# Six-layer decoder: layer 3's first expert pairs drained during layer 2's last normalisations, and half 1's gates two tiles later

## What was changed

On VectorE, pair 2 of tile 0 is drained inside the wait for the root of the first normalisation, pair 4 behind that normalisation's shift, and pair 6 inside the wait of the second. On ScalarE, tile 0's pairs 5 and 7 are scaled before the root of the second normalisation. On TensorE, the transposes of half 1's x come after pair 3 of tile 1 and its logits after pair 5. The logits' bank is bank 7 instead of one of 4 to 6. VectorE's part of half 1's logits moves from tile 1 (ahead of pair 4) to tile 2 (ahead of pair 6), and the gates from the end of tile 1 to tile 3 (ahead of pair 6). GpSimd waits with tile 0's additions for the second normalisation. The number of operations on data is the same.

```
-        self.refine(dve, step, src, eps)
+        self.refine(dve, step, src, eps, meanwhile)
...
         dve.tensor_scalar(var, self.mean_var[:, k, :, 1], eps, None, ALU.add).then_inc(self.variance_ready, 1)
+        if meanwhile is not None:
+            meanwhile()
         dve.wait_ge(self.root_ready, self.on_dve)
...
-        plan += ["logit1"] if g == 1 else []
...
-    ring.update(core.ring.plan(["gateT0", "x1", "gateT1", "out0"], (7,)))
+    ring.update(core.ring.plan(["gateT0", "x1", "logit1", "gateT1", "out0"], (7,)))
...
                 project(g, 0)
                 if g >= 3:
                     attend(g - 3)
-                if g == 1:
-                    turn_x(1)
                 project(g, 1)
...
                 if g >= 2:
                     score(g - 2)
+                project(g, 3)
+                if g == 1:
+                    turn_x(1)
+                for j in (4, 5):
+                    project(g, j)
                 if g == 1:
                     logits(1)
-                for j in (3, 4, 5):
-                    project(g, j)
...
+                scale_pair(g, 1)
                 if g == 1:
                     unit_of(1)
-                    move_x(1)
-                    round_x(1)
-                scale_pair(g, 1)
+                scale_pair(g, 3)
                 if g == 0:
                     core.norm.act(act, step)
                     two["leave"](1)
-                scale_pair(g, 3)
-                if g == 0:
-                    core.norm.act(act, step)
-                    two["finish"](1)
                 elif g == 1:
+                    move_x(1)
+                    round_x(1)
+                elif g == HT - 1:
                     rest_of(1)
                 if g >= 2:
                     prob_exp(g - 2)
                 scale_pair(g, 5)
                 scale_pair(g, 7)
+                if g == 0:
+                    core.norm.act(act, step)
+                    two["finish"](1)
...
             pool.wait_ge(scaled, PAIRS // 2 * (g + 1))
+            if g == 0:
+                pool.wait_ge(squares, 4)
...
                 add_pair(g, 0)
                 if g == 0:
-                    two["leave"](1)
+                    two["leave"](1, lambda: add_pair(0, 2))
+                    add_pair(0, 4)
+                    two["move"](1)
+                    two["finish"](1, lambda: add_pair(0, 6))
+                    unit_of(1)
+                    continue
                 add_pair(g, 2)
-                if g == 0:
-                    two["move"](1)
-                    two["finish"](1)
-                    unit_of(1)
                 if g >= 2:
                     maximum(g - 2)
-                if g == 1:
-                    logits(1)
                 add_pair(g, 4)
...
+                if g == HT - 2:
+                    logits(1)
+                elif g == HT - 1:
+                    gates(1)
                 add_pair(g, 6)
                 if g >= 2:
                     move_prob(g - 2)
-                if g == 1:
-                    gates(1)
```

More of the change, by code:

```diff
@@ L231, in dve, with shifts_of @@
                 ins.then_inc(ready, 1)
-    def shifts_of(self, dve, step, src, eps=1e-5):
-        self.refine(dve, step, src, eps)
+    def shifts_of(self, dve, step, src, eps=1e-5, meanwhile=None):
+        self.refine(dve, step, src, eps, meanwhile)
         k = (self.on_dve - 1) % 2
@@ L250, in apply, with refine @@
                            bias=self.shift[:, i:i + 1]).then_inc(self.applied, 1)
-    def refine(self, dve, step, src, eps):
+    def refine(self, dve, step, src, eps, meanwhile=None):
         k = self.on_dve % 2
@@ L1406, in norm_ff, with leave @@
             core.norm.dve(dve, step, xt[:, half(b)], h[:, half(b)], ready=h_ready)
-        def leave(b):
+        def leave(b, meanwhile=None):
             hb = half(b)
@@ L1419, in leave @@
             else:
-                core.norm.shifts_of(dve, step, xt[:, hb])
+                core.norm.shifts_of(dve, step, xt[:, hb], meanwhile=meanwhile)
         def move(b):
@@ L1428, in move, with finish @@
             step(dve.tensor_tensor(xt[:, hb], xt[:, hb], x_bias[:, hb], ALU.add))
-        def finish(b):
-            core.norm.shifts_of(dve, step, xt[:, half(b)])
+        def finish(b, meanwhile=None):
+            core.norm.shifts_of(dve, step, xt[:, half(b)], meanwhile=meanwhile)
             var, root = core.norm.last()
```

## The computation

```
x = layernorm(x + L0_attn(x));   x = layernorm(x + L0_xattn(x, ctx))     # layers 1, 2
x = layernorm(x + L0_ffn(x));    x = layernorm(x + L1_attn(x))           # layers 3, 4
x = layernorm(x + L1_xattn(x, ctx));  x = layernorm(x + L1_ffn(x))       # layers 5, 6

# end of layer 2 (L0_xattn): the feed-forward part, its norm, then the norm of the line above
xt = xt + gelu(h @ W1 + b1) @ W2 + b2
return layernorm(xt, g_norm_out, b_norm_out)

# layer 3 (L0_ffn): 16 experts, head width 64, two blocks of 512 tokens, causal
logits = normalize(x) @ normalize(sim_matrix) - sigmoid(gates)
gated  = relu(logits);  mask = gated > 0, or the two largest where none is
rw     = softmax(where(mask > 0, gated, -inf))
q = sum_e rw[e] * (x @ q_proj[e]);  k, v likewise
attn   = softmax(causal(q @ k.T / 8)) @ v
out    = sum_e rw[e] * (attn @ o_proj[e])
```

## Where the time went without the edit

| | before |
|---|---|
| time, median of 3 (us) | 615.49 (613.86 to 616.13) |
| profiled execution (us) | 602.51 |
| its span (us) | 600.7 |
| mean granted TensorE clock | 0.885 |
| TensorE busy | 470.5 us, 78% |
| VectorE busy | 439.9 us, 73% |
| ScalarE busy | 274.4 us, 46% |
| GpSimd busy | 248.6 us, 41% |
| layer 3's pairs | 222.5 to about 296 us of the span |

### Profiler output for the unedited kernel

How to read it: one execution, slowest core, us unless ns; L and a number is a source line. 1 busy time by engine, 2 the same in 40 slices (tenths; PEclk the granted TensorE clock), 3 DMA queues, 4 the chain that set the end, 5 groups by cost and what they waited for, 6 DMA issues and landing times. The chain is left out here.

```text
span 600.7 us, 12059 instructions
## 1 busy us (share of the span) xinstructions
PE 470.5 (78%) x4154; PEld 353.0 (59%) x4154; DVE 439.9 (73%) x1471; ACT 274.4 (46%) x677; POOL 248.6 (41%) x283
## 2 busy tenths in 40 slices
PE   3898629868559786799898999877689879689980
PEld 1565504545537654777694668765367745279970
DVE  4699889978946856765787999996578657237746
ACT  4599921220303254355502867552265513157732
POOL 3642694555736010555201533350275134516640
PEclk9979955688779966799999999989979989969996
DMA  8300030500000005704300000000563200151121
GB/s 236 122 2 2 1 113 30 169 9 1 1 1 0 2 0 139 142 2 84 60 1 0 1 2 2 1 2 3 189 289 102 48 0 30 59 141 46 49 83 59
DMA packets 27997, 33.37 MB, mean 56 GB/s; under 512 B 4961, under 2 KB 21073, under 8 KB 27426
## 3 DMA queue, kind: packets, MB, share of 16 engines
q1 hardware_dynamic: 26002, 29.13, 16.7%
q0 software_dynamic: 1504, 3.15, 1.6%
q10 hardware_dynamic: 432, 0.33, 0.3%
HBM read 26.44 MB, written 6.16 MB: 54 GB/s over the span
## 5 line engine op out<-in xcount | busy, mean ns | idle before, releaser
L2076 POOL TENSOR_TENSOR ea_scaled_rows<-ea_scaled_rows 128x768 f32<-128x768 f32 (+2 forms) x21 | 24.0, 1142 | 50.5 <-ACT ea_scaled_rows L1990 49.4
L3597 POOL DMA_INDIRECT em_results<-em_y_slot,slot_rows x31 | 29.7, 958 | 28.9 <-DVE em_y_slot L3724 28.3
L277 ACT ACTIVATE norm_log<-norm_var 128x4 f32<-128x4 f32 x20 | 4.1, 204 | 73.7 <-DVE norm_var L262 73.6
L3468 PE MATMUL banks<-em_slotT,em_weights 128*128 128x128 f32 x248 | 35.3, 289 | 2.6 <-ACT em_weights L3360 2.6
L3715 DVE SCALAR_TENSOR_TENSOR em_innerT<-banks,em_bias_of,em_soft 128x128 f32<-128x128 f32 x62 | 18.9, 347 | 23.3 <-ACT em_soft L3539 20.4
L3468 PEld LDWEIGHTS banks<-em_slotT,em_weights 128*128 128x128 f32 x248 | 32.5, 204 | 3.2 <-issue 3.2
L38 PE MATMUL banks<-ea_w_high,ea_x_high 128*128 128x384 f32 x64 | 27.4, 428 | 8.7 <-DVE ea_acc L2167 8.5
L1990 ACT ACTIVATE ea_scaled_rows<-banks,ea_gate 128x192 f32<-128x192 f32 x64 | 23.3, 418 | 18.7 <-PE banks L38 18.5
L2738 POOL TENSOR_TENSOR ga_to_end<-ga_cum 128x512 f32<-128x512 f32 x8 | 9.1, 1137 | 44.7 <-DVE ga_to_mid L2800 44.7
L3135 POOL TENSOR_TENSOR ca_prob<-ca_prob,ca_most 128x1232 f32<-128x1232 f32 x8 | 18.0, 2248 | 17.6 <-DVE ca_most L3188 17.6
L3539 ACT ACTIVATE em_soft<-banks,em_bias_of 128x128 f32<-128x128 f32 x62 | 19.4, 364 | 12.2 <-PE banks L3468 11.9
(11 more groups left out here) (509 smaller groups left out, 1515.7 us busy)
## 6 DMA issues: line engine op xcount, KB each, us to landing
em_up<-in_em_up SPq DMA_DIRECT2D x3, 1536.0 KB, 10.9
ea_wide<-ea_gates SPq DMA_DIRECT2D x4, 1024.0 KB, 11.5
em_down<-in_em_down SPq DMA_DIRECT2D x3, 768.0 KB, 12.3
em_slots<-slot_rows SPq DMA_DIRECT2D x1, 2108.0 KB, 9.8
w_qkv<-in_w_qkv SPq DMA_DIRECT2D x1, 1536.0 KB, 7.4
slot_rows<-em_slots SPq DMA_DIRECT2D x1, 1360.0 KB, 8.4
cos_half<-in_cos_half SPq DMA_DIRECT2D x1, 1024.0 KB, 6.8
sin_half<-in_sin_half SPq DMA_DIRECT2D x1, 1024.0 KB, 9.0
```

The lines of the kernel that those rows point to most:

```text
L2076: step(pool.tensor_tensor(scaled_rows[:, k, 0:n], scaled_rows[:, k, 0:n], scaled_rows[:, k, n:2 * n], ALU.add))
L3468: ins = pe.matmul(s.ps[:, k * P:(k + 1) * P], weights[:, n % NW, k // 2, k % 2 * P:(k % 2 + 1) * P], slotT[:, n], start=True, stop=True, s ...
L3597: pool.indirect_dma_start(core.results[:, :], bass.IndirectOffsetOnAxis(ap=slot_rows[:, s, P:P + 1].bitcast(U32), axis=0), y_slot[:, s % N ...
```

## Measured

New time over old: 1.0059, so slower.

The changed kernel takes 608.83 us (median of 29 runs, 605.59 to 614.84); the kernel before, measured beside it in as many, takes 607.86 us (602.45 to 617.1). The ratio is 1.0059, with a 95% interval of 1.0031 to 1.0087: slower by 0.6%, where 0.7% faster was forecast. The ratio leaves disturbed runs out, which is why it is larger than that of the two medians.

A forecast was written before the change was run, and what follows sets the result against it. The prediction took TensorE to be held by the PSUM banks that VectorE drains. Its terms, 2.0 + 0.9 + 0.5 + 3.5 + 1.0 - 3.5, gave 4.4 us less: 611.2 us, range 607.8 to 614.6.

The forecast's parts named there:

- tile 1 starts 2.0 us earlier: End of tile 0: pair 4 drains during the apply, not behind the second normalisation; tile 1 starts at about 235.3, not 237.31.
- pair 7 gains nothing: Tile 0: pair 6 starts about 1.2 us earlier, but pair 7 gains nothing, as it waits for ScalarE, behind the apply.
- the 0.86 us wait for ScalarE's copy of the gates goes: TensorE's 0.86 us wait for the gate copy goes, since the transposes of x come after pair 3; counted as 0.9.
- the 3.53 us behind the gates in tile 2 go: Tile 2: the gates' wait of 3.53 us goes, counted as 3.5, with the half clock behind it, about 1.0.
- the 2 us allowed: Tile 3: half 1's gates, now ahead of pair 6, cost TensorE 2 us of new waits.
- the logits cost 1 us of new waits: Tile 2: half 1's logits, about 3 us of VectorE ahead of pair 6, cost 1 us; TensorE can run about 2.3 ahead.
- 0.5 us of clock is given back: Tiles 2 and 3: besides the new waits behind logits and gates, 0.5 us is lost to the clock.
- all of it is passed on: Behind layer 3: the whole 4.4 us gain reaches the total, since layer 4 needs layer 3's last rows.
- The forecast's strongest case for slower: Tile 3: gates meet GpSimd's additions, hold pairs for 5 us; clock 0.50 through tiles 2 to 4; 616.5 us; slower: chance 0.08.

## Looking back

### Why the prediction was wrong

The forecast was 4.4 us less. It came out 0.6% more by the ratio, 1.0 us by the medians (608.83 against 607.86). The median lies inside the range of 607.8 to 614.6 only because that range was set around an earlier level of the kernel before, 615.49 us from three runs; the direction was wrong.

The main cause of the loss: the logits of the second half were put on VectorE ahead of tile 2's pair 6. Both that pair's bank and the copy that tile 0's attention needs wait behind them, TensorE idles 3.57 us, and tile 3 then runs largely at half clock. (Tile g is the g-th 128 tokens of layer 3; their experts go in pairs 0 to 7, each pair in one of four PSUM banks in turn.) Tiles 2 and 3 together take 20.21 us against 11.99, which is 8.2 us and eats up the 7.5 us won in tiles 0 and 1 (24.06 against 31.52). With the logits moved behind that pair and that copy, and nothing else, layer 3 took 85.6 and 88.5 us in two traces against 91.0, and the median on the same chip was 3.07 us lower (606.51 against 609.58); the ratio to the kernel before fell from 1.010 to 1.002. Tiles 2 and 3 then took 17.1 and 17.8 us: this gives back 2.5 to 3.1 of the 8.2, and a wait of 2.5 to 2.9 us is left in tile 3. (The 85.6 also hold 2.3 us less in tile 1, ahead of what was moved, where the clock was higher in that trace.) That takes away most of the loss and does not bring the forecast gain: layer 3 was then shorter than in the kernel before (85.6 and 88.5 us against 90.1 and 89.7), but the stretch behind it took 124.2 and 123.5 us, and the kernel was not faster.

Point by point:

- Forecast: tile 1 starts 2.0 us earlier, as pair 4 of tile 0 is drained during the first normalisation. The size held by luck. Tile 1's first drain came 14.23 us after tile 0's, against 16.16: 1.93 less. TensorE itself began tile 1 8.65 us after tile 0's first drain, against 14.80, which is 6.15 earlier (232.06 and 237.31 us of the spans): the forecast said that pair 7 gains nothing, since it overlooked that ScalarE now scales pair 3 ahead of the first root, and pairs 6 and 7 ran back to back. In tile 1 it then stopped for 2.34 us at pair 2, whose bank is held by tile 0's pair 6, drained only inside the second normalisation. The part for tile 0 alone shortened layer 3 by 3.0 us; beside the other part it added nothing to tiles 0 and 1 (24.06 us, and 23.66 without it), since tile 1 ran at a granted clock of 0.54 instead of 0.83.
- Forecast: the 0.86 us wait for ScalarE's copy of the gates goes. This small step failed too: the transposes of x waited 1.57 us for that copy at their new place, so the term of 0.9 was none.
- Forecast: the 3.53 us behind the gates in tile 2 go. They did. Tile 1, with logits and gates gone from VectorE, fell from 15.36 to 9.83 us. In tile 3 the gates took 2.4 us (264.12 to 266.53), with GpSimd idle, and cost TensorE about 1.0 instead of the 2 us allowed.
- Forecast: the logits cost 1 us of new waits, since TensorE can run 2.3 us ahead. This is the first of the three steps that carry the miss: 3.57 us in place of 1. It was counted by banks alone. TensorE works in order, and in front of pair 1 of tile 3 it has tile 0's attention, whose input VectorE copies behind the logits and pair 6. And the logits were priced at 3 us; they took 4.24 (251.77 to 256.01), because one small operation stood 1.78 us beside an addition of GpSimd's, the very thing seen on the gates before and charged to the gates alone. With the copy alone put ahead of the logits, there was a wait of 3.73 us at pair 6's bank instead.
- Forecast: 0.5 us of clock is given back. The second of the three, and the largest term of the miss in layer 3: tile 3 took 10.78 us at a granted clock of 0.59, against 6.39 at full clock before, and of these 4.4 us more TensorE was busy 3.8 (9.79 against 5.97 us). The wait of 3.57 us was followed by half clock (1.2 GHz) for 8.7 us, until 265.8. In the kernel before, the wait of 3.53 us was followed by half clock for 3.2 us only, until 258.2. Why a wait of the same length costs so much more here is open; the second trace of the changed kernel repeats it (10.79 us at 0.59).
- Forecast: all of it is passed on, since layer 4 needs layer 3's last rows. The third of the three. The layers behind do not take a fixed time. Layer 4 and the start of layer 5 took 120.0 and 126.7 us in two traces of the kernel before, and 121.4 in both of the changed one. Delaying the end of layer 3 by 0.9 and 1.8 us, in the changed kernel, with four and eight small copies ahead of its first residual, made them 124.6 and 127.1, and the median 611.92 and 616.51 against 609.58.

So 0.9 to 1.3 us of the loss is shown to lie in layer 3, in two traces of each kernel (90.99 and 91.00 against 90.09 and 89.69). The rest of the 0.6% lies outside it, where nothing was edited. That the changed kernel's later layers respond to where layer 3 ends is shown by the two delayed kernels, by one trace of each and by the medians. That the change hits a worse place more often than the kernel before does is likely (its lowest run is 605.59 us, that of the kernel before 602.45), but two traces of each do not settle it.

The forecast's strongest case for slower had the gates meeting GpSimd's additions in tile 3 and the clock staying low through tiles 2 to 4, for 616.5 us. Its mechanism came near: it struck one tile earlier and with the logits, and of these tiles the clock stayed low in tile 3 alone. In the kernel with the copy ahead of the logits it struck with the gates too (a wait of 3.63 us).

### What to carry to other kernels

Before moving a block of small operations on a draining engine, list everything that stands behind it in that engine's order, and look for each in the order of the engine that waits: what stops an in-order TensorE is the first of them, not the one with the most banks left. Price a wait of 3 us together with the half clock behind it; here that was 3.8 us more in one tile. And where the clock moves in the layers behind, a gain read from one layer is compared in that layer's own stretch, over two traces, before it is looked for in the total; a shorter stretch need not come with a shorter total, as the kernel with the logits moved shows.

### What the runs showed of the hardware that was not expected

- A delay of 1.8 us at the end of layer 3 in the changed kernel lengthened the next stretch by 5.7 us (127.1 against 121.4) with the same work: TensorE was busy 109.21 us in it instead of 105.30, at a granted clock of 0.92 instead of 0.97. The Trainium skill, "TensorE: Matmul & The Clock Gate", section "What's actually happening", says that the window in which TensorE's activity is judged is free-running and does not reset when a kernel starts. The traces agree so far as the clock of one kernel differed between two executions: with the logits moved behind pair 6, tile 1 ran at 0.69 in one and at 0.55 in the other, 7.55 and 9.83 us.
- An operation of VectorE's on 128x4 numbers, 0.16 to 0.18 us alone, took 1.78 us beside a GpSimd addition of 1.80. In another trace two in a row, one on 128x64 numbers (0.19 alone) and one on 128x4, took 1.80 and 1.01:

```profile
252.32 1.80 DVE L2139 TENSOR_SCALAR ea_rest<-ea_logit 128x64 f32<-128x64 f32 x1
254.16 1.01 DVE L2141 TENSOR_SCALAR ea_most<-ea_best 128x4 f32<-128x4 f32 x1
```

  (this is the kernel with the copy ahead of the logits). VectorE's additions from a PSUM bank into `ea_acc` kept to 0.41 to 0.42 us in all 56 cases of the changed kernel, GpSimd busy or not.
